# Newton steps of the norms moved from VectorE to POOL, and a DRAM copy cut in three

### Which function is being tuned?

```python
h = (x - mu) * rsqrt(var + 1e-5) * ln_scale + ln_bias
q, k, v = up(h @ w_down.T)                 # 16 heads; q and k rotated (RoPE)
attn = softmax(q @ k.T / 8)
y = (attn @ v) @ w_out.T + x
x1 = layernorm(x + y)
h = silu(x1 @ w1 * s1) * (x1 @ w2 * s2)
h = gelu(h @ h1 * sh1); h = gelu(h @ h2 * sh2)
out = layernorm(x1 + h @ w3 * s3)
```

### What does the change do?

The nine operations of the three Newton steps leave VectorE for both norms inside attention; the prologue's norm and the one at the end of attention keep them. POOL does them in twelve operations, each waiting for the one before: for the attention norm after the second round's sums, for the later norm between `add_parts(b, 2)` and `rope_los(b, 0, 3)`. VectorE's norm waits for the chain's count before it normalises. The copy of the weights, one DMA of 1,408 KB at a sequence's start, becomes three of at most 512 KB, each behind a round of moves.

```diff
+def newton(eng, v, vh, y, t, chain, base, halves, count):
+    eng.wait_ge(chain, base + 2 * TT + 3)
+    n = base + 2 * TT + 3
+    for i in range(NEWTON):
+        if i:
+            eng.wait_ge(chain, n)
+        v.tensor_tensor(t[:], y[:], y[:], ALU.mult).then_inc(chain, 1)
+        eng.wait_ge(chain, n + 1)
+        v.tensor_tensor(t[:], t[:], vh[:], ALU.mult).then_inc(chain, 1)
+        eng.wait_ge(chain, n + 2)
+        v.tensor_scalar(t[:], t[:], 1.5, None, ALU.add).then_inc(halves, 1)
+        eng.wait_ge(halves, NEWTON * count + i + 1)
+        v.tensor_tensor(y[:], y[:], t[:], ALU.mult).then_inc(chain, 1)
+        n += 3
...
-    for _ in range(NEWTON):
+    for _ in range(0 if iterate else 3 * NEWTON):
+        n[0] += 1
+        wait_for[0] = n[0]
+        yield
+    for _ in range(NEWTON if iterate else 0):
...
+            def copy_w(b, i):
+                first, past = 1024 * i, min(1024 * i + 1024, WF_COLS // NB)
+                sp.dma_start(w_copy_v[b][:, first:past], wf_v[b][:, first:past]).then_inc(w_copied, 16)
...
-                sp.dma_start(w_copy_v[b], wf_v[b]).then_inc(w_copied, 16)
...
                 moves(b, 1, 1)
+                copy_w(b, 0)
                 moves(b, 0, 2)
+                copy_w(b, 1)
                 moves(b, 1, 2)
+                copy_w(b, 2)
                 moves(b, 0, 3)
...
                 combine(pool, nc.gpsimd, b, 0, 2)
+                if not last:
+                    newton(pool, nc.gpsimd, *ln_t[3:], ln1_chain, LN_STEPS * (b + 1), y_halves,
+                           2 * b - 1 if b else 0)
                 rope_los(pool, nc.gpsimd, b, 0, 2)
...
                 add_parts(b, 2)
+                if not first:
+                    newton(pool, nc.gpsimd, *ln_t[3:], ln2_chain, LN_STEPS * (b - 1), y_halves,
+                           2 * b - 1 if last else 2 * b)
                 rope_los(pool, nc.gpsimd, b, 0, 3)
```

More of the change, by code:

```diff
@@ L156, with layernorm @@
 TAIL_AT = (0, 3, 4, 5, 6)
-def layernorm(nc, dve, rows, dst, stats, mv, ve, vh, y, t, chain, base):
+def newton(eng, v, vh, y, t, chain, base, halves, count):
[12 more added lines that the diff above has]
+        n += 3
+def layernorm(nc, dve, rows, dst, stats, mv, ve, vh, y, t, chain, base, iterate=True):
     n = [0]
@@ L315, in build @@
         w_copied = sem("w_copied")
+        y_halves = sem("y_halves")
         wf_loaded = [sem(f"wf{i}_loaded") for i in range(len(WF_AT))]
@@ L524, in load_weights @@
             def load_weights():
-                sp.wait_ge(w_copied, 16 * NB)
+                sp.wait_ge(w_copied, 3 * 16 * NB)
                 sp.wait_ge(s_ready, 2 * H * NB)
@@ L921, in misc, with ln1, ln2 @@
                         nc.vector.tensor_tensor(v, ps_m[:, 0:D], v, ALU.add).then_inc(done["out"], 1)
-            def ln1(b):
+            def ln1(b, iterate=False):
                 dve.wait_ge(xn_loaded, 16 * b + 16)
-                return layernorm(nc, dve, xn, xn, *ln_t, ln1_chain, LN_STEPS * b)
-            def ln2(b):
+                return layernorm(nc, dve, xn, xn, *ln_t, ln1_chain, LN_STEPS * b, iterate)
+            def ln2(b, iterate=False):
                 dve.wait_ge(done["out"], 2 * TT * b + 2 * TT)
-                return layernorm(nc, dve, xr, xr, *ln_t, ln2_chain, LN_STEPS * b)
+                return layernorm(nc, dve, xr, xr, *ln_t, ln2_chain, LN_STEPS * b, iterate)
             def prologue():
@@ L944, in prologue @@
                 rm_v = rm[:].rearrange("p (k m) s -> p k m s", m=2)
-                all_of(ln1(0))
+                all_of(ln1(0, iterate=True))
                 dve.wait_ge(loaded["lnsb"], 16)
@@ L1363, in seq @@
                         if first:
-                            all_of(ln2(NB - 1))
+                            all_of(ln2(NB - 1, iterate=True))
                         else:
```

### What did one profiled run look like?

How to read it: one execution, slowest core, us unless ns; L and a number is a source line. 1 busy time by engine, 2 the same in 40 slices (tenths; PEclk the granted TensorE clock), 3 DMA queues, 4 the chain that set the end, 5 groups by cost and what they waited for, 6 DMA issues and landing times.

```text
span 1830.7 us, 25223 instructions
## 1 busy us (share of the span) xinstructions
PE 1724.0 (94%) x8513; PEld 1368.8 (75%) x8513; DVE 1150.3 (63%) x2082; ACT 1236.4 (68%) x2494; POOL 696.3 (38%) x500
## 2 busy tenths in 40 slices
PE   5799999999999999999999959899999999999997
PEld 3567767777777777767777747688888888888886
DVE  6677887887887887887887758434242433334142
ACT  3688888888888888888888858434344443434342
POOL 2576666676676667666667640000000000000000
PEclk8899999999999999999999989999999999999999
DMA  5544454454464464454464460600000000000000
GB/s 163 139 113 115 125 137 114 124 138 114 125 144 108 124 148 109 123 145 108 118 150 108 116 163 21 253 12 1 24 23 1 23 1 24 0 24 14 10 12 13
DMA packets 72337, 161.37 MB, mean 88 GB/s; under 512 B 18576, under 2 KB 32144, under 8 KB 70544
## 3 DMA queue, kind: packets, MB, share of 16 engines
q1 hardware_dynamic: 72208, 159.74, 33.8%
HBM read 50.61 MB, written 19.92 MB: 39 GB/s over the span
## 4 chain that ended last, share of the span: by engine, by line
PE 61%; SPq 15%; DVE 6%; DMA 6%; ACT 5%; issue 4%; POOL 3%; ACTq 0%; DVEq 0%
PE bank L1203 32%; SPq L413 8%; SPq L416 7%; PE ps_t L632 5%; PE ps_s L619 5%; PE ps_v L645 4%; PE ps_m L591 3%; PE bank_y L1203 3%; PE ps_v L646 3%; DMA xn<-x 3%; POOL hl L402 3%; DVE pt_lo L865 2%; PE ps_m L578 2%; DMA k_st<-hl 2%; ACT pt_hi L738 2%
## 5 line engine op out<-in xcount | busy, mean ns | idle before, releaser
L865 DVE TENSOR_TENSOR pt_lo<-ps_t,pt_hi 128x512 fp32r<-128x512 f32 x512 | 344.0, 685 | 144.7 <-ACT pt_hi L738 141.4
L738 ACT ACTIVATE pt_hi<-ps_t 128x512 fp32r<-128x512 f32 x512 | 298.6, 599 | 91.0 <-PE ps_t L632 62.6
L729 ACT ACTIVATE ex<-ps_s,negmax 128x512 f32<-128x512 f32 x512 | 348.0, 691 | 8.7 <-DVE negmax L859 8.0
L632 PE MATMUL ps_t<-ident,ex 128*128 128x128 f32 x2048 | 312.2, 275 | 12.1 <-DVE pt_lo L865 9.1
L632 PEld LDWEIGHTS ps_t<-ident,ex 128*128 128x128 f32 x2048 | 248.5, 141 | 91.5 <-DVE pt_lo L865 25.9
L859 DVE TENSOR_REDUCE negmax<-ps_s 128x2 f32<-128x1024 f32 x256 | 311.1, 1215 | 2.0 <-PE ps_s L619 2.0
L619 PE MATMUL ps_s<-k_st,q_st 128*128 128x512 f32 x1024 | 299.6, 415 | 2.7 <-DMA k_st<-v_st 2.7
L1309 ACT ACTIVATE whole<-bank,sc 128x512 f32<-128x512 f32 x128 | 88.1, 688 | 281.7 <-PE bank L1203 281.7
L645 PE MATMUL ps_v<-pt_hi,v_st 128*128 128x512 f32 x512 | 244.3, 477 | 23.1 <-DVE pt_lo L865 21.7
L402 POOL TENSOR_TENSOR hl<-rm,hl 128x1024 fp32r<-128x1024 f32 x61 | 146.7, 2404 | 233.4 <-ACT hl L761 233.4
L1203 PE MATMUL bank<-act_b,w_r 128*128 128x512 f32 x1024 | 233.4, 389 | 0.0
(11 more groups left out here) (151 smaller groups left out, 2410.0 us busy)
## 6 DMA issues: line engine op xcount, KB each, us to landing
k_st<-hl SPq DMA_DIRECT2D x496, 128.0 KB, 2.4
q_st<-hl SPq DMA_DIRECT2D x496, 64.0 KB, 2.0
w_dram<-wf SPq DMA_DIRECT2D x8, 1408.0 KB, 6.6
xn<-wf SPq DMA_DIRECT2D x16, 512.0 KB, 3.7
w_r<-w_dram SPq DMA_DIRECT2D x2, 4096.0 KB, 16.0
xn<-x SPq DMA_DIRECT2D x8, 512.0 KB, 7.4
xr<-x SPq DMA_DIRECT2D x8, 512.0 KB, 4.1
x_dram<-xr SPq DMA_DIRECT2D x8, 512.0 KB, 3.2
```

Of the source, the lines that this page charges most:

```text
L632: ins = nc.tensor.transpose(ps_t[:, kt % 2, t * P:(t + 1) * P], ex[:, h % 2, t, kt * P:(kt + 1) * P], ident[:])
L729: nc.scalar.activation(ex[:, h % 2, t, :], ps_s[:, t, :], ACT.Exp, bias=negmax[:, h % 2, t:t + 1], accum_out=rsum[:, h, t:t + 1]).then_inc ...
L738: nc.scalar.activation(pt_hi[:, kt % 2, :], ps_t[:, kt % 2, :], ACT.Copy).then_inc(pt_hi_done, 1)
L865: nc.vector.tensor_tensor(pt_lo[:, kt % 2, :], ps_t[:, kt % 2, :], pt_hi[:, kt % 2, :].bitcast(F32), ALU.subtract).then_inc(pt_lo_done, 1)
```

### How long did it take before?

| what | value |
|---|---|
| time, median of 3 | 1833.92 us (1832.92 to 1834.81) |
| the profiled execution's own time | 1832.61 us |
| its span | 1830.7 us |
| busy over the span | PE 1724.0, ACT 1236.4, DVE 1150.3, POOL 696.3 us |
| busy from 440 to 577 us, one sequence of attention | PE 132.87, ACT 119.43, DVE 112.59, POOL 91.02 us |
| POOL's idle time before hl, waiting for ScalarE | 233.4 us over the span, 6.75 us ahead of 486.22 us |

### What was expected?

TensorE was taken as the bound in the attention part, busy 132.9 of 137 us per sequence. 1834 + 20 (later norm's stalls) - 2 (copy in three) = 1852 us, range 1837 to 1864.

### Did it help?

New time over old: 1.0085, so slower.

The changed kernel takes 1849.66 us (1847.81 to 1852.34, four runs) against 1833.42 us (1832.42 to 1834.81, four runs) for the kernel before: 1.0085 of it, 95% interval 1.0067 to 1.0102. The span of the profiled execution went from 1830.7 to 1846.0 us.

A forecast was written before the change was run, and what follows sets the result against it.

The forecast's parts named there:

- Nine tiny operations a norm leave VectorE: VectorE, 14 norms: losing 1.8 us of operations in each, hardly on the path, gains nothing to 3 us in all.
- Twelve dependent operations on POOL: POOL, per norm: about 0.17 us fixed time each plus dependent starts of 0.08 to 0.24 us, 3 to 4.9 us.
- In the attention norm they are free: Attention norm: POOL was idle there for 6.75 us, so its added operations cost nothing.
- In the later norm they delay the low part of hl: Between sum into ua and rotation's low part: ScalarE stalls some 2.8 us, TensorE runs dry, seven sequences, plus 20 us.
- The copy cut in three gives 2 us: Weights' copy: xn lands earlier, which VectorE awaited 4.7 us in all; TensorE sees perhaps half, 2 us.
- The strongest way to the other side: ScalarE's idle time absorbs its stall; shorter VectorE queue and earlier load bring 6 us: 1828 us; faster by over 0.2%, 0.08.

### Why was the prediction right?

The forecast was slower by 18 us, to 1852 us; 1849.66 us was measured. The main cause was named: the Newton steps of the norm after attention, done by POOL ahead of the rotation's low part. Moving these same operations one step down, behind the low part, turned 1849.66 us (1.0085 of the kernel before, in its own comparison) into 1830.25 us (0.9969), and the seven waits of ScalarE for the moves into q_st, 21.9 us together, are the time lost. (The two comparisons have medians of 1833.42 and 1835.92 us for the kernel before.) Two terms of the sum were off in size, in opposite directions.

- *Nine tiny operations a norm leave VectorE, for a gain of nothing to 3 us.* Right, at the lower end. With the attention norm's steps on POOL and the later norm's left on VectorE the kernel took 1826.79 us, against 1826.02 us with all steps on VectorE and the same copy. In the changed kernel VectorE's next operation waited 1.42 us for ScalarE in the attention norm and 1.92 us in the later one. What VectorE gained in operations it mostly lost again, as its operations on xr slowed beside POOL's (11.0 to 23.7 us).
- *Twelve dependent operations on POOL cost 3 to 4.9 us a norm.* They cost 3.31 us, near the lower end. The bound of 0.17 us for one operation came from two widths, and 0.20 was measured; one started every 0.29 us.
- *In the attention norm they are free.* Right. POOL stood idle for 6.75 us there before and for 3.33 us after.
- *In the later norm they delay the low part of hl, then the 16 moves, then their landing, then ScalarE's next copy into hl, about 2.8 us of it unabsorbed, in seven sequences: 20 us.* Right in mechanism, slightly low: 22.2 us by the starts of the copies, because in most sequences there was less slack than the 0.5 us allowed for: in two of the seven sequences ScalarE had already waited 0.47 and 0.64 us for q_st at that copy. TensorE, busy for 132.9 of 137 us, took nothing of it back.
- *The copy cut in three gives 2 us.* This is the term that was mis-sized. Alone it took the kernel to 0.9945 of the time before (0.9927 to 0.9963), some 10 us, or 6.9 us by the spans of the two profiles. One thing had been missed and one sized too small. At the start of sequence 0 the copy of 1,408 KB stood ahead of a round of moves in the queue, and ScalarE waited 4.81 us for them; with the copy behind that round it waited 1.41 us. And the load of xn landed in 4.2 us where it had taken 7.4 behind the large copy, which took away VectorE's wait of 4.7 us; between the copies into hl around it, six sequences won 4.1 us, nearly all of it and not half.
- *The strongest way to the other side: ScalarE makes up its stall from its own idle time.* It did not. It has 17.6 us of that in a sequence of 137 us, but 12.3 us of it are waits for TensorE, which was itself held up, and the kernel fell behind by 22.2 us over seven waits of 21.9 us.

The two errors, 2 us too little loss and some 5 us too little gain, partly cancel, so the nearness of 1852 to 1849.66 is better than the sum deserved.

What the prediction and the experiments' forecasts left out is what POOL's later start does to VectorE. With the steps behind the low part the kernel stayed 4 us above the one with the copy cut in three alone: POOL's two sums now ran beside VectorE's operations on xr, and TensorE waited 7.7 us in six places for what VectorE does next. By the starts of ScalarE's copies 3.3 us were lost in those places; another 1.6 us lie in a stretch of lower granted clock. One forecast missed its range: with the later norm's steps alone on POOL, and the copy in one piece, the kernel took 1862.08 us where 1853 to 1858 was expected, in part for a lower granted clock.

### What carries over to other kernels?

Work moved to an idle engine costs what it puts in front of that engine's next product, not what the engine's idle share suggests. Look for the one row where two operations run back to back without idle time, and follow the chain behind the second; here a low part, 10 us of issued moves and their landing ended exactly where the next engine arrived. If the moved work has slack of its own, put it behind the operation on the chain, where the same steps cost 4.9 us beside the copy in three alone and not 22.2 (spans of the profiles). Look also at what the moved work pushes later on its new engine, and what that then runs beside: here two sums of POOL came to lie under four operations of VectorE. And change one thing at a time: a helpful part, the copy in three, worth 0.55% alone, was hidden behind a harmful one.

### What did the runs show of the hardware?

- Small dependent operations on POOL, 128x4 elements, take 0.20 us each (0.22 with a constant) and start every 0.29 us when each waits for the one before. On VectorE, in the kernel before, the same steps took 0.16 us and started every 0.20.
- VectorE's TENSOR_SCALAR from SBUF to SBUF, 128x256 in float32, takes 0.40 us alone, and up to 1.51 us when POOL's additions of 1.3 us run beside it. Over the 28 such operations on xr the median is 816 ns in the kernel with the later norm's steps one line down, behind the low part, and 403 ns in the one with only the weights' copy cut in three. The rows in this order:

```profile
L188 DVE TENSOR_SCALAR xr<-xr,ln_mv,ln_y x28: 399/816/1512, 253.8 to 1076.8; 128x256 f32<-128x256 f32 x28
```

```profile
L188 DVE TENSOR_SCALAR xr<-xr,ln_mv,ln_y x28: 400/403/410, 254.7 to 1070.4; 128x256 f32<-128x256 f32 x28
```

  (Columns: least, median and most ns, first and last start.) The Trainium skill, page "SBUF — State Buffer", section "Who interferes with whom", states that VectorE and GpSimd share a pair of ports, that `tensor_scalar` can take it, and that the one that comes second "fully blocks" for the other's whole instruction. The trace agrees in the size: of four such operations, which take 1.37 us together when alone, the first took 1.51 and the second 1.38 us, each about one of POOL's additions (at 389.81 and 391.06 us), and the four together 3.46 us. It does not show who came second: by the recorded starts VectorE's first operation was 0.07 us ahead of POOL's. No run took the overlap away by itself; in the changed kernel it is there too (median 803 ns), beside the wait of ScalarE for the moves.
- A round of 16 moves occupies the issuing queue for 10.0 to 11.8 us. In the fourth sequence of the changed kernel ScalarE waited for such a round, and its copy started 11.5 us after the first issue (526.56 to 538.06 us). The Trainium skill, page "DMA: Bandwidth & Descriptors", section "Anatomy of one DMA — SWDGE (gpsimd) path", puts the fixed part, setup and completion handling, of a DMA issued by GpSimd at about 2.0 us. The moves here are issued by the sync engine, and the profile's median from issue to landing for those of 64 KB is 2.0 us.
- In the changed kernel six of the seven stalls ended in a wait of TensorE for ScalarE of 2.33, 1.63, 1.59, 1.77, 2.53 and 1.68 us, in order of time. The mean granted clock of the 4 us behind was 0.59 and 0.57 for the first and the fifth, the two longest, and 1.00 for the four others. The stretches behind the first and the third (from to, length, busy us and instructions of PE, PEld, DVE, ACT and POOL, granted clock, DMA share, GB/s):

```profile
263.00:267.00 4.00, 3.91 (x14) 3.19 (x15) 2.22 (x3) 2.75 (x8) 4.00 (x3) 0.59 0.95 279
...
539.00:543.00 4.00, 3.00 (x15) 1.97 (x15) 2.19 (x3) 3.41 (x9) 3.80 (x3) 1.00 0.88 268
```

- With the later norm's steps alone on POOL, and the copy in one piece, TensorE's granted clock had a mean of 0.74 from 970 to 990 us, between its levels of 1.00 (2.4 GHz) and 0.50 (1.2 GHz), where it was 1.00 in the kernel before and in the changed one. Just ahead of it TensorE had stood idle for 3.28 us, as the timeline of that kernel shows:

```profile
966.97 0.60 PE L658 MATMUL ps_t<-ident,ex 128*128 128x128 f32 x4
970.86 0.80 PE L595 MATMUL ps_m<-wv_hi,c_hi 128*128 128x512 f32 x1 [3.28 <-ACT rq L809]
```

  The kernel fell 3.2 us further behind from 969 to 1,003 us. That the idle time brought the clock down is likely by the order of the two, here and in the changed kernel, and no run tested it by itself.
